# Row maxima as two extra rows of the query and key stacks, output scaling on ScalarE and GpSimd, and two unread transpositions a slot

## The diff under test

The negated maxima, in their two parts, become rows 48 and 49 of each query stack, by way of DRAM: ScalarE copies them out of PSUM as before, one transfer stores them, two load them into the stacks. The key stacks have ones in these rows. The product with the picking vector and the making of that vector go. In slots 2 to 51 two unread transpositions of 128 x 128 stand in the place of the picking products. The two heads of a slot have two adjacent banks and one exponential of 1024 elements a row. The scores for the maxima run 12 slots ahead instead of 10. For all images but the last ScalarE copies the transposed output out of PSUM and GpSimd divides by the sums, where VectorE did it. The maxima of an image's halves are transposed after slots 1 and 5 of the image before it, instead of 3 and 7. The stacks are loaded by 8 transfers instead of 12 for each pair of images and half.

```diff
-    AHEAD = 10
+    AHEAD = 12
-    PBUF = 11
-    OBUF = 6
+    PBUF = 12
+    PARTS = 2
+    STACK = SPLIT + PARTS
+    OBUF = 7
+    LOADS = 8
...
-                   ("qkv", 3, 0): 6, ("qkv", 3, 1): 7, ("qkv", 3, 3): 8, ("qkv", 3, 4): 9}
-        NEG_AT = {("qkv", 2, 5): 0}
+                   ("qkv", 3, 0): 6, ("qkv", 3, 1): 7, ("qkv", 3, 2): 8, ("qkv", 3, 3): 9, ("qkv", 3, 4): 10, ("qkv", 3, 5): 11}
+        NEG_AT = {("qkv", 2, 5): 0, ("qkv", 3, 3): 1}
 
         def neg_after(s):
 
             b, i = s // UNITS, s % UNITS
-            if s == 1:
-                return (0, 1)
-            if i in (3, 7) and b + 1 < B:
+            if s >= 0 and i in (1, 5) and b + 1 < B:
                 return (b + 1, i // 4)
 
         def out_after(s):
 
             b, i = s // UNITS - 1, s % UNITS
-            if b >= 0 and i in ((3, 5) if b < B - 1 else (3, 4)):
-                return (b, i // 4 if b == B - 1 else (i - 3) // 2)
+            if b >= 0 and i in ((3, 7) if b < B - 1 else (3, 4)):
+                return (b, i // 4)
...
+            def store_max(b, half):
+
+                eng.wait_ge(s_neg, 2 * b + half + 1)
+                eng.dma_start(neg_dram[b, half], negrow[0:MROWS, half].bitcast(fp32)).then_inc(s_negst[half], 16)
+
+            def load_max(b, half):
+
+                r, c = (b // 2) % 2, (b % 2) * N
+                eng.wait_ge(s_negst[half], 16 * (b + 1))
+                for v in range(2):
+                    first = HALF * v + SPLIT
+                    src = neg_dram[b, half, HALF * v:HALF * v + 4 * PARTS].rearrange("(a u) n -> a u n", a=PARTS)
+                    eng.dma_start(qs[first:first + PARTS, r, 4 * half:4 * half + 4, c:c + N].bitcast(fp32), src).then_inc(s_maxrow[half], 16)
...
+            store_max(0, 0)
-            for i in range(4):
+            for i in range(2):
                 store_qk(3, i)
+            load_max(0, 0)
+            for i in range(2, 4):
+                store_qk(3, i)
+            store_max(0, 1)
 
             wait_filled(eng, ("qkv", PAIRS - 1, 0))
             for i in range(2):
                 eng.wait_ge(s_store[i], 32 * PAIRS)
-            for part in range(4):
+            for part in range(2):
                 load_ffn(0, part)
+            load_max(0, 1)
+            for part in range(2, 4):
+                load_ffn(0, part)
 
             for s in range(SLOTS):
+                if neg_after(s - 1):
+                    store_max(*neg_after(s - 1))
+                if neg_after(s - 3):
+                    load_max(*neg_after(s - 3))
...
             def add_attention(b, t):
                 u = NT * b + t
                 wait_drained(eng, ("out", b, t))
+                if b < B - 1:
+                    v = out_s[:, u % 2].rearrange("p (h r) -> p h r", r=OROWS)
+                    link(eng.tensor_tensor(recip[:, t], v[:, :, D], mone[:], ALU.pow))
+                    link(eng.tensor_tensor(att[:, u % 2, :].rearrange("p (h d) -> p h d", d=D), v[:, :, 0:D],
+                                           recip[:, t].unsqueeze(2).broadcast_to([P, HEADS, D]), ALU.mult))
                 h = hid[:, b // 2, t, b % 2, :]
                 eng.tensor_tensor(h, h, att[:, u % 2, :], ALU.add).then_inc(s_h2, 1)
...
-            eng.wait_ge(s_ident, 1)
-            link(eng.tensor_reduce(picked[:], ident[:].rearrange("p (v c r u) -> p u v c r", v=2, c=8, r=2)[:, :, :, 0], AX.XY, ALU.add))
-            eng.tensor_copy(pick[:], picked[:]).then_inc(s_pick, 1)
...
-            def exp_head(n):
-                eng.wait_ge(s_p2, n // 2 + 1)
-                if n == 0:
+            def exp_slot(s):
+
+                n = 2 * s
+                eng.wait_ge(s_p2, s + 1)
+                if s == 0:
 
                     eng.wait_ge(s_gray, B)
                 if n >= PBUF:
-                    eng.wait_ge(s_av, (n - PBUF) // 4 + 1)
-                eng.activation(probs[:, n % PBUF], p2[n % 4][:, :], ACT.Exp).then_inc(s_exp, 1)
+                    eng.wait_ge(s_av, (n + 1 - PBUF) // 4 + 1)
+                eng.activation(probs[:, n % PBUF:n % PBUF + 2].rearrange("p v n -> p (v n)"), p2[s % 2][:].rearrange("p v n -> p (v n)"),
+                               ACT.Exp).then_inc(s_exp, 1)
...
+            def copy_out(b, t):
+                u = NT * b + t
+                wait_entry(eng, ("out", b, t))
+                if u >= 2:
+                    eng.wait_ge(s_h2, u - 1)
+                eng.activation(out_s[:, u % 2], entry_bank(("out", b, t))[:, :], ACT.Copy).then_inc(s_oc, 1)
...
             for s in range(SLOTS):
-                exp_head(2 * s)
-                exp_head(2 * s + 1)
+                exp_slot(s)
                 if s % 2 == 1 and 3 <= s < SLOTS - 1:
                     copy_av((s - 3) // 2)
                 if neg_after(s):
                     neg_rows(*neg_after(s))
+                if out_after(s):
+                    copy_out(*out_after(s))
...
             def scores_by_key(s):
...
                 if u % 4 == 0:
-                    wait_drained(eng, ("neg", b, u // 4))
+                    eng.wait_ge(s_maxrow[u // 4], 32 * (b + 1))
...
-                if n >= 4:
-                    eng.wait_ge(s_exp, n - 2)
-                for v in range(2):
-                    rows = slice(HALF * v, HALF * v + SPLIT)
-                    eng.matmul(p2[(n + v) % 4][:, :].rearrange("p (t n) -> p t n", t=NT), pick[rows, u % 4:u % 4 + 1].broadcast_to([SPLIT, P]),
-                               negrow[rows, u // 4].unsqueeze(1).broadcast_to([SPLIT, NT, N]), start=True, stop=False)
+                if s >= 2:
+                    eng.wait_ge(s_exp, s - 1)
+                if 2 <= s < SLOTS - AHEAD:
+                    keep_busy(2, p2[s % 2][:, 0])
                 for t in range(NT):
                     for v in range(2):
-                        rows = slice(HALF * v, HALF * v + SPLIT)
-                        ins = eng.matmul(p2[(n + v) % 4][:, t * N:(t + 1) * N], ks[rows, r, u, c + t * P:c + (t + 1) * P],
-                                         qs[rows, r, u, c:c + N], start=False, stop=t == NT - 1)
+                        rows = slice(HALF * v, HALF * v + STACK)
+                        ins = eng.matmul(p2[s % 2][:, v, t * N:(t + 1) * N], ks[rows, r, u, c + t * P:c + (t + 1) * P],
+                                         qs[rows, r, u, c:c + N], start=True, stop=True)
                 ins.then_inc(s_p2, 1)
```

More of the change, by code:

```diff
@@ L80, in vit_tower_kernel @@
     unused = at("unused", 18.375, [P, 1], fp32)
-    pick = at("pick", 18.5, [P, 4], fp32r)
-    picked = at("picked", 18.5625, [P, 4], fp32)
+    mone = at("mone", 18.5, [P, HEADS], fp32)
     negrow = at("negrow", 18.75, [NCOL, 2, N], fp32r)
@@ L120, in vit_tower_kernel @@
     masks = at("masks", 141.25, [P, 3, HALF], fp32)
+    ones = at("ones", 142, [PARTS, N], fp32)
     qs = at("qs", 143, [P, 2, UNITS, COLS], fp32r)
@@ L143, in vit_tower_kernel @@
     probs = at("probs", 43, [P, PBUF, NT * N], fp32)
-    otr_b = at("otr_b", 65, [P, 2, N], fp32)
+    otr_b = at("otr_b", 135, [P, 3, N], fp32)
+    out_s = at("out_s", 131, [P, 2, COLS], fp32)
     otr_a = at("otr_a", 139, [P, 4, N], fp32)
@@ L158, in vit_tower_kernel @@
     nt_l = at("nt_l", 107, [P, 2, KE, COLS], fp32r)
-    yf = at("yf", 57, [P, 2, COLS], fp32)
-    osb = at("osb", 61, [P, 2, COLS], fp32)
+    yf = at("yf", 59, [P, 2, COLS], fp32)
+    osb = at("osb", 63, [P, 2, COLS], fp32)
     y_h = at("y_h", 143, [P, 2, FT, COLS], fp32r)
     y_l = at("y_l", 175, [P, 2, FT, COLS], fp32r)
-    qk_dram = nc.dram_tensor("qk_parts", [PAIRS, 2, 2, E, COLS], fp32).ap()
+    MROWS = HALF + 4 * PARTS
+    neg_dram = nc.dram_tensor("max_parts", [B, 2, MROWS, N], fp32).ap()
+    qk_dram = nc.dram_tensor("qk_parts", [PAIRS, 2, E, 2, COLS], fp32).ap()
     def norms_of(p):
@@ L176, in sem @@
             return ctx.enter_context(nc.semaphore(name))
-        bank = [ctx.enter_context(nc.psum_tensor(f"bank{r}", [P, COLS], fp32)) for r in range(8)]
-        p2 = bank[3:7]
-        av = bank[7]
+        bank = [ctx.enter_context(nc.psum_tensor(f"bank{r}", [P, COLS], fp32)) for r in range(3)]
+        p2 = [ctx.enter_context(nc.psum_tensor(f"slot{r}", [P, 2, COLS], fp32)) for r in range(2)]
+        bank += [p2[r][:, v] for r in range(2) for v in range(2)]
+        av = ctx.enter_context(nc.psum_tensor("av", [P, COLS], fp32))
+        bank.append(av)
         s_scharr = sem("scharr_loaded")
@@ L197, in vit_tower_kernel @@
         s_border = sem("gray_borders_zeroed")
-        s_pick = sem("pick_ready")
+        s_ones = [sem("ones_ready"), sem("ones_stacked0"), sem("ones_stacked1")]
+        s_negst = [sem("max_rows_stored0"), sem("max_rows_stored1")]
+        s_maxrow = [sem("max_rows_stacked0"), sem("max_rows_stacked1")]
+        s_oc = sem("out_rows_copied")
         s_band = sem("band_ready")
@@ L350, in vit_tower_kernel, with taken_by_scalar @@
         assert len(entry) == len(entries)
```

(73 more changed lines are left out.)

## The computation

```python
h = tok(x, scharr)                                  # edge maps, (8, 256, 256)
n = layernorm(h)
q, k, v = heads(n @ Wq + bq) @ Wp, heads(n @ Wk + bk) @ Wp, heads(n @ Wv + bv)   # 16 heads of 16
attn = softmax(einsum('bnhi,bmhi->bnhm', q, k) / sqrt(16), axis=-1)
h = h + einsum('bnhm,bmhe->bnhe', attn, v).reshape(8, 256, 256)
h = h + 0.5 * (silu(layernorm(h) * gamma + beta @ W1 + b1) @ W2 + b2)
```

## Where the time went without the edit

| | before |
|---|---|
| time, median of 2 runs | 295.1 us (295.01 to 295.18) |
| the profiled execution's own time / its span | 296.42 us / 294.7 us |
| TensorE (PE) busy | 279.1 us, 95% of the span |
| VectorE (DVE) busy | 205.5 us, 70% |
| ScalarE (ACT) busy | 173.2 us, 59% |
| GpSimd (POOL) busy | 145.3 us, 49% |
| L925 negated maxima, 128 x | 82.0 us, 683 ns each |
| L1137 exponentials, 128 x, 512 elements a row | 66.3 us, 602 ns each |
| L1330 picking products, 128 x | 26.2 us, 404 ns each |
| idle of TensorE until the picking vector was ready | 0.6 us |
| shares of the chain that ended last | PE 71%, DVE 9%, ACT 6% |

### Its profile

The page is one execution under the profiler, slowest core; times in us unless marked ns, Lnnn a source line. Parts: engine busy times, 40 slices in busy tenths (PEclk is TensorE's granted clock), DMA queues, the critical chain, the costliest instruction groups (busy, mean ns, idle before and its releaser), DMA issues.

```text
span 294.7 us, 6337 instructions
## 1 busy us (share of the span) xinstructions
PE 279.1 (95%) x2336; PEld 217.2 (74%) x2336; DVE 205.5 (70%) x394; ACT 173.2 (59%) x330; POOL 145.3 (49%) x286
## 2 busy tenths in 40 slices
PE   5999787999998999999999999999999999999996
PEld 5776657786876666766667665667998898989985
DVE  7759899469986888888898887616936724632323
ACT  2456987855323787777777786776444354434450
POOL 7894488111100127593668665086679389400000
PEclk9999999999997999999999999999999999999999
DMA  6967658988979605577660000000001000200202
GB/s 203 308 197 225 181 188 256 204 273 251 332 202 352 238 6 162 177 219 214 188 186 5 0 2 1 2 3 0 2 0 50 25 0 1 73 0 0 73 0 71
DMA packets 27310, 35.90 MB, mean 122 GB/s; under 512 B 5184, under 2 KB 16272, under 8 KB 27280
## 3 DMA queue, kind: packets, MB, share of 16 engines
q1 hardware_dynamic: 27184, 35.43, 39.6%
q10 hardware_dynamic: 96, 0.07, 0.1%
HBM read 24.42 MB, written 10.49 MB: 118 GB/s over the span
## 4 chain that ended last, share of the span: by engine, by line
PE 71%; DVE 9%; ACT 6%; issue 5%; POOL 4%; DMA 3%; ACTq 1%; SPq 1%; DVEq 0%; POOLq 0%
PE bank L1227 35%; PE bank L1355 9%; PE bank L1307 9%; PE bank L1330 5%; PE bank L1335 4%; DVE negmax L925 3%; PE bank L1373 3%; DMA halo_x<-in_x 2%; PE bank L1365 2%; PE bank L1244 2%; PE bank L1381 1%; ACTq L401 1%; ACT absd L1104 1%; POOL rstd L639 1%; ACT hid L1101 1%
## 5 line engine op out<-in xcount | busy, mean ns | idle before, releaser
L925 DVE TENSOR_REDUCE negmax<-bank 128x2 f32<-128x512 f32 x128 | 82.0, 683 | 8.3 <-PE bank L1307 7.9
L1137 ACT ACTIVATE probs<-bank 128x512 f32<-128x512 f32 x128 | 66.3, 602 | 30.6 <-PE bank L1335 30.6
L979 DVE TENSOR_TENSOR y_l<-yf,y_h 128x512 fp32r<-128x512 f32 x32 | 24.1, 754 | 38.6 <-ACT yf L1163 38.5
L1160 ACT ACTIVATE y_h<-bank,b1col 128x512 fp32r<-128x512 f32 x32 | 22.0, 689 | 47.7 <-PE bank L1227 47.6
L1227 PE MATMUL bank<-w_h,y_h 128*128 128x256 f32 x128 | 36.8, 288 | 0.4 <-DVE osb L987 0.4
L1227 PE MATMUL bank<-w_l,y_h 128*128 128x256 f32 x128 | 36.2, 282 | 0.0
L1227 PE MATMUL bank<-w_h,y_l 128*128 128x256 f32 x128 | 36.1, 282 | 0.0
L1355 PE MATMUL bank<-probs,vals 128*32 128x256 f32 x512 | 34.3, 385 | 0.0
L1307 PE MATMUL bank<-ks,qs 48*128 48x256 f32 x256 | 32.5, 332 | 1.6 <-DVE negmax L925 0.9
L1307 PEld LDWEIGHTS bank<-ks,qs 48*128 48x128 f32 x256 | 19.6, 187 | 15.8 <-DVE negmax L925 7.2
L650 POOL TENSOR_SCALAR negsplit<-negmax 128x8 fp32r<-128x8 f32 x32 | 5.9, 204 | 42.6 <-DVE negmax L925 28.9
(11 more groups left out here) (164 smaller groups left out, 599.4 us busy)
## 6 DMA issues: line engine op xcount, KB each, us to landing
xr<-in_x SPq DMA_DIRECT2D x8, 768.0 KB, 7.5
qs<-qk_parts SPq DMA_DIRECT2D x48, 128.0 KB, 3.2
ks<-qk_parts SPq DMA_DIRECT2D x48, 128.0 KB, 3.4
qk_parts<-qk_h SPq DMA_DIRECT2D x16, 256.0 KB, 3.1
qk_parts<-qk_l SPq DMA_DIRECT2D x16, 256.0 KB, 3.2
wraw<-in_L_ffn_fc_q SPq DMA_DIRECT2D x4, 512.0 KB, 4.4
wscale<-in_L_ffn_fc_scales SPq DMA_DIRECT2D x4, 512.0 KB, 6.9
out<-osb SPq DMA_DIRECT2D x16, 128.0 KB, 1.8
```

Of the source, the lines that this page charges most:

```text
L925: eng.tensor_reduce(negmax[:, b % 2, u, v], entry_bank(key)[:, :].rearrange("p (t k) -> p t k", t=NT), AX.X, ALU.max, negate=True).then_in ...
L979: eng.tensor_tensor(y_l[:, p % 2, f], yf[:, n % 2], y_h[:, p % 2, f].bitcast(fp32), ALU.subtract).then_inc(s_y, 1)
L1137: eng.activation(probs[:, n % PBUF], p2[n % 4][:, :], ACT.Exp).then_inc(s_exp, 1)
L1160: eng.activation(y_h[:, p % 2, f], src, ACT.Silu, bias=b1col[:, f:f + 1])
```

## Forecast, written ahead of the run

TensorE was taken to set the pace in the slots, busy 19.86 of 20 us. Gains less possible delays summed to about 2 to 3 us, giving 292.5 us, between 288.0 and 297.0 us.

## Timing with the edit

Slower: a run takes 31.8% more time than it did.

The changed kernel takes 389.63 us (median of 11 runs, 386.72 to 392.37) against 295.34 us before (10 runs): a ratio of 1.318, 95% interval 1.313 to 1.323. It is 94 us slower. The changed kernel's profiled execution has a span of 389.8 us.

The account below looks back on a forecast made before the run.

Parts of the forecast that it names:

- gains of 0.5, 1.5, 0.6 and 0.5 us: Exchange in 50 slots 0.5; 14 slots without transpositions 1.5; wait for the picking vector 0.6; VectorE's scaling moved, 0.5 us.
- two delays of about 1 us each: Four more 683 ns maxima on VectorE in the projections; the maxima's way through DRAM for slot 4, behind the weights' transfers.
- moves to engines with room, for about 0.5 us of small waits: In the slots, VectorE's scaling goes to engines with room, counted as about 0.5 us of small waits.
- the way to the other side: Late slots or a first-maxima wait idle TensorE, its clock falls; with a 2 us stall about 299 us; chance 0.08 (slower by over 2%).
- the late slots and the first maxima: Where TensorE might idle: late slots without picking products or transpositions, or a wait for the first maxima; about 299 us.
- The transpositions were priced at 0.22 us a pair: In 50 slots, two transpositions of about 0.22 us replace 0.23 us of picking products; 0.5 us gained, within error.
- The maxima's way through DRAM: Before slot 4, the maxima's transfers behind the weights' transfers may delay the slots by about 1 us.
- the picking vector's wait of 0.6 us: The wait for the picking vector goes, a gain of 0.6 us.

## Looking back

### Why the prediction was wrong

The prediction was 292.5 us, a gain of 2 to 3 us, with 288 to 297 us as its range. The kernel took 389.6 us against 295.3 us. (The terms of the prediction's own sum are gains of 0.5, 1.5, 0.6 and 0.5 us and two delays of about 1 us each, which gives a gain of 1.1 us with both delays and 3.1 us with neither.)

**The main cause** is the scaling of the outputs on GpSimd, in front of the split of the row maxima for which TensorE waits. With the scaling put back on VectorE and all else as changed, the kernel took 318.6 us: 71 of the 94 us. The step that failed said that VectorE's scaling "moves to engines with room, for about 0.5 us of small waits". The waits were 39.9 us, and they cost a second time by way of the clock. Three things were not looked at.

*How much room there is in the slots.* GpSimd was 49% busy over the whole span, but in one image of the slots (110.56 to 123.80 us) it was busy for 9.98 of 13.24 us before:

```profile
core 0: us, PE busy (x) PEld busy (x) DVE busy (x) ACT busy (x) POOL busy (x), PEclk, DMA share, GB/s
110.56:123.80 13.24, 13.16 (x158) 8.71 (x157) 11.46 (x20) 10.05 (x23) 9.98 (x16) 1.00 0.55 167
```

The power and the product add 2 x (2.92 + 0.62) = 7.1 us to each image. By estimate GpSimd then needs 17 us for an image that took 13.24 us, so it would set the pace even in the best order. With the scaling moved alone, in the kernel before, GpSimd was busy for 17.57 to 18.43 of every 20 us from 110 to 190 us, and that kernel took 327.6 us, 30.5 us more than before.

*What else stands in that engine's queue.* GpSimd also splits the row maxima, which TensorE transposes after slots 1 and 5 of an image, with the score products of the next slots behind. In the changed kernel the split comes after the scaling and a weight step. For one half image the chain is 0.60 us of copying on ScalarE, then on GpSimd 2.93 us for the power, 0.62 for the product, 0.72 for the sum, 1.22 for the weights and about 0.8 for the split; TensorE had 3.3 us of work for two slots meanwhile at full clock and stood for the rest, 39.9 us in 11 waits. With only the split moved ahead of the scaling, and every operation kept, the kernel took 330.1 us in the shorter of two runs, 59.5 us less; GpSimd then worked without a pause, 8.8 to 9.0 us a half image, and the kernel stayed above the 318.6 us. In the Trainium skill, "TensorE: Matmul & The Clock Gate", section "Architectural detail", GpSimd's queue is called strict first in, first out (for each of its cores); the trace agrees, as the split began at 139.30 us, when the weight step ahead of it was done.

*What the operation costs on the new engine.* VectorE's reciprocal of 16 values a row took 257 ns; GpSimd's power of the same 16 took 2914 ns. The trace before had the price. GpSimd's powers there, for the normalisation, took 701 ns for 2 values a row and 1009 to 1020 ns for 4 (the middle ones of the three numbers, ns), some 154 to 160 ns for each further value; 14 more values give 2.86 to 2.93 us by estimate:

```profile
L933 DVE RECIPROCAL recip<-bank 128x16 f32<-128x16 f32 x16 | 4.1, 257 | 8.0 <-PE bank L1373 7.8
```

```profile
L639 POOL TENSOR_TENSOR rstd<-vareps,mhalf x8: 697/701/1137, 25.1 to 67.9; 128x2 f32<-128x2 f32 x8
L668 POOL TENSOR_TENSOR rstd<-vareps,mhalf x4: 1018/1020/1298, 170.4 to 233.1; 128x4 f32<-128x4 f32 x4
L674 POOL TENSOR_TENSOR rstd<-share,mhalf x4: 1007/1009/1019, 172.3 to 236.2; 128x4 f32<-128x4 f32 x4
```

With a product in place of the power, which leaves out the reciprocals, the kernel took 333.7 us in the shorter of two runs, 55.9 us less. This and the 59.5 us of the other order are not to be added: both shorten the same waits, from 39.9 us to 5.5 us with the other order and to 11.9 us without the power. The Trainium skill, "GPSIMD Engine Reference", section "Engine selection", sets elementwise work with two inputs on GpSimd at about twice VectorE's time; here the product with the reciprocals comes to 1.5 times (620 against 424 ns), the power to 11 times the reciprocal.

**The wait was paid twice.** The prediction named the way to the other side rightly in kind, that TensorE falls idle and its clock falls, but put it on the late slots and the first maxima and priced it at 299 us. In the changed kernel the granted clock was 0.67 on the mean from 130 to 190 us. Behind the waits it was at its lower level, 0.51 from 126.05 to 132.22 us and 0.50 from 140.22 to 146.50 us: 16 products with the values took 1.86 us there, 1.00 us at full clock. With the waits filled by 30 unread transpositions each, the clock stayed at 1.00 from 110 to 230 us and the kernel took 362.1 us: 27.5 us were the clock's. With the 39.9 us of standing that is 67 us, near the 71 us that putting the scaling back gave. The Trainium skill, "TensorE: Matmul & The Clock Gate", section "HAM oscillation", describes this same round, there with a wait for a transfer: a short stretch of work, a wait, and the next stretch begun at the lower clock. The trace agrees with 1.2 GHz behind the waits and 2.4 GHz once they are filled.

**The transpositions were priced at 0.22 us a pair, in exchange for 0.23 us of picking products.** This term was mis-sized as well. At full clock two slots took 2.79 us before and 3.27 us in the changed kernel: 0.24 us a slot more and not 0.01 us less, by estimate 12 us over 50 slots. The distance from a pair to the next score products is 0.37 us, and these take 0.43 instead of 0.24 us; the scores for the maxima that follow, once in two slots, win 0.19 us back. The prediction took its price from transpositions that followed one another (30 in a row took 3.49 us, which confirms it for those), and did not ask what a pair costs between products of other heights. "TensorEngine Tiling (Array Packing)" in the Trainium skill, section "Key Properties", says that changing the tiling mode drains TensorE; the trace shows the longer products, though not the cause. But the 12 us did not come back: with the scaling on VectorE, the kernel took 314.4 us without the transpositions and 318.6 us with them. Without them TensorE waited for VectorE 19 times (9.2 us) and its clock was 0.51 between 130 and 150 us, in an execution of 324.8 us; the shorter runs, too, have a lower mean clock without them (0.962 to 0.967 against 0.972 to 0.989).

**The maxima's way through DRAM** was expected to delay slot 4 by about 1 us; instead it delayed the first slot. The slots began at 97.06 us instead of about 91.2 us: the first store of maxima, issued at 82.48 us behind eight stores and eight loads, was over only 11.47 us later in the chain, and the load of the rows followed at 93.97 us:

```profile
82.48 11.47 DMA max_parts<-negrow
...
94.65 2.16 DMA qs<-max_parts
```

After that no slot waited for these rows. Not all of the 5.9 us was lost: from 75 us to the first slot TensorE worked for 17.63 us instead of 14.95 us, so it stood for 3.2 us longer than before.

**What worked as meant, but is too small to see:** the exponential of 1024 elements took 1022 ns against 2 x 602 ns, and the picking vector's wait of 0.6 us went. VectorE was less busy (10.31 us from 110 to 130 us against 17.33 us), but mostly for lack of work to do.

**What stays open:** some 21 us between the kernel with the scaling on VectorE and the kernel before. The later start, 6.4 us of waits for the split that are left there, the transpositions and the clock all have a part; how the 21 us divide between them was not separated. The move alone, in the kernel before, cost 30.5 us, and the rest of the change alone 21.4 us, but together they cost 94 us. The places may explain the other 42 us. In the changed kernel outputs come after slots 3 and 7, the splits stand at slots 4 and 0 on GpSimd, right behind the scaling, and TensorE transposes the maxima after slots 5 and 1: two slots of other work between an output and the transposition that its scaling holds up. In the kernel before outputs come after slots 3 and 5, the splits stand at slots 1 and 5, the latter ahead of that slot's output, and the maxima are transposed after slots 3 and 7, so that four to six slots lie between. This is argued, and no run moved these places alone.

### What to carry to other kernels

Before work is moved to an engine "with room", add its time to the engine's busy time in the stage where it will run, not to the mean over the span; then list what else stands in that engine's queue and who waits for it, and put the short things that others wait for ahead of the long ones. Price the operation from the same operation on that engine at another size, two sizes if the trace has them: here three lines of the profile before would have given about 2.9 us. And here a wait of TensorE of some 4 us in every half image cost more than its length, since the work behind it ran at half speed; count both.

### What was unexpected of the hardware

- GpSimd's power grew with the number of elements a row, 701, 1009 to 1020 and 2914 ns for 2, 4 and 16, about 158 ns an element; the same kind of instruction as a product took 249 ns for 16.
- Unread transpositions in TensorE's waits, 3.49 us of them in the wait shown, held the granted clock at 1.00 and made the kernel 27.5 us faster than standing still did.
- Four 50-row score products took 0.43 us between pairs of 128-row transpositions; four 48-row ones took 0.24 us behind two 48-row products in the same row groups.
- A store of 72 KB issued after 16 larger transfers on the same queue was over 11.47 us after its issue.
